# Three rope tables moved from VectorE to GpSimd in a fused transformer block, with new orders of work around them

## The diff under test

The tables of the second, third and fourth place are computed on GpSimd, those of the second and third right behind the first tile's product; the first stays on VectorE. `qT` has four buffers in place of two. ScalarE starts its two fetches in the other order. All engines' orders are changed in the first tiles and in the last three, among them the filler: 10 matmuls in place of 8 at the very start and 22 in place of 33 after it. The middle of the orders is as it was. The diff is cut to the declarations, the functions, and the orders of the first tiles:

```diff
-WARM = 8
+WARM = 10
...
+QDEEP = 4
...
-        qT = sb("qT", [P, 2, GROUPS, P])
+        qT = sb("qT", [P, QDEEP, GROUPS, P])
...
+        def rope_tables(eng, j):
+
+            eng.wait_ge(ld_trig, 32)
+            for i in range(2):
+                w = normw[:, i, :].rearrange("p (h d) -> p h d", h=NH)
+                eng.tensor_tensor(cosw[:, j, i, :].rearrange("p (h d) -> p h d", h=NH), w,
+                                  trig_s[:, j, i, 0, :].unsqueeze(1).to_broadcast([P, NH, HD]), ALU.mult).then_inc(c_rope[j], 1)
+                for a in range(2):
+                    eng.tensor_tensor(sinw[:, j, i, :].rearrange("p (h a d) -> p h a d", h=NH, a=2)[:, :, a, :],
+                                      w[:, :, HALF * (1 - a):HALF * (2 - a)],
+                                      trig_s[:, j, i, 1, HALF * a:HALF * (a + 1)].unsqueeze(1).to_broadcast([P, NH, HALF]),
+                                      ALU.mult).then_inc(c_rope[j], 1)
+
...
-                            last = pe.matmul(dst, qT[rows, t % 2, n, queries], flat[:, keys], start=True, stop=True)
+                            last = pe.matmul(dst, qT[rows, t % QDEEP, n, queries], flat[:, keys], start=True, stop=True)
...
             keep_busy(WARM, 3)
             pe.wait_ge(c_ident, 1)
             pe.wait_ge(c_zero, 1)
-            modulation_rows(0, 7)
-            modulation_T(0, 7, (m_shift_s[0], 0))
+            modulation_rows(0, 5)
             x_T(0)
-            keep_busy(5, 3)
+            keep_busy(4, 3)
+            modulation_T(0, 1)
             queries_keys(0)
             values(0, (a_hT, 0))
-            keep_busy(12, 3)
-            gate_rows(1)
+            keep_busy(10, 3)
             x_T(1, (a_v, 0))
+            gate_rows(6, (a_qk, 0))
             keep_busy(2, 3)
-            rotated_T(0)
+            rotated_T(0, (m_shift_s[0], 0))
             keep_busy(6, 3)
-            score_group(0, 0, (m_rows_s, 0))
-            queries_keys(1, (a_qk, 0))
-            modulation_rows(1, 7, (m_cols_s[0], 0))
+            queries_keys(1, (m_rows_s, 0))
+            score_group(0, 0, (m_cols_s[0], 0))
             values(1, (a_hT, 1))
-            keep_busy(3, 5, (a_k, 0), (a_q, 0))
+            scores_T(0, 1, (a_k, 0), (a_q, 0))
             score_group(0, 1)
             x_T(2, (a_v, 1))
-            keep_busy(3, 5)
             scores_T(0, 0, (a_qk, 1))
-            keep_busy(2, 5)
-            modulation_T(1, 4, (a_hT, 2))
-            scores_T(0, 1, (a_k, 0), (a_q, 0))
+            modulation_rows(1, 4, (a_hT, 2))
+            rotated_T(1, (a_exp[1], 0))
+            scores_T(0, 3)
+            score_group(1, 0)
+            modulation_T(1, 5, (a_k, 1), (a_q, 1))
+            scores_T(0, 2, (m_shift_s[1], 0))
             queries_keys(2, (a_exp[0], 0))
-            scores_T(0, 2, (m_cols_s[1], 0))
-            rotated_T(1, (a_exp[1], 0))
-            scores_T(0, 3, (m_shift_s[1], 0))
-            score_group(1, 0)
             values(2, (a_exp[2], 0))
             heads(0, 0, (a_exp[3], 0))
+            score_group(1, 1)
             heads(0, 1)
...
             def queries_T(t):
-                done(act, p_s[0], t - 2)
-                done(act, p_s[1], t - 2)
+                done(act, p_s[0], t - QDEEP)
+                done(act, p_s[1], t - QDEEP)
                 done(act, p_kq, t)
-                act.activation(qT[:, t % 2, :, :].rearrange("p n k -> p (n k)"), ps[:, B_KQ, 0:D], ACT.Identity).then_inc(a_q, 1)
+                act.activation(qT[:, t % QDEEP, :, :].rearrange("p n k -> p (n k)"), ps[:, B_KQ, 0:D], ACT.Identity).then_inc(a_q, 1)
...
+            act.dma_start(wmod_s[:, 0, 0:2 * D], wmod[0:P, 0:2 * D]).then_inc(ld_mod, 16)
             act.dma_start(xs[:, 0, 0, :], x_t[0]).then_inc(ld_x[0], 16)
-            act.dma_start(wmod_s[:, 0, 0:2 * D], wmod[0:P, 0:2 * D]).then_inc(ld_mod, 16)
             act.wait_ge(ld_c, 16)
             act.activation(ec[:, :, :], c_s[:, :, :], ACT.Exp, scale=-1.0).then_inc(m_exp, 1)
-            modulation_rows(0, 7)
-            modulation(0, 7)
+            modulation_rows(0, 5)
+            modulation(0, 1)
             hidden(0)
             squares(0)
+            queries_keys(0)
             values(0)
...
             def rope_table(j):
-
-                dve.wait_ge(ld_trig, 32)
-                for i in range(2):
-                    w = normw[:, i, :].rearrange("p (h d) -> p h d", h=NH)
-                    dve.tensor_tensor(cosw[:, j, i, :].rearrange("p (h d) -> p h d", h=NH), w,
-                                      trig_s[:, j, i, 0, :].unsqueeze(1).to_broadcast([P, NH, HD]), ALU.mult).then_inc(c_rope[j], 1)
-                    for a in range(2):
-                        dve.tensor_tensor(
-                            sinw[:, j, i, :].rearrange("p (h a d) -> p h a d", h=NH, a=2)[:, :, a, :],
-                            w[:, :, HALF * (1 - a):HALF * (2 - a)],
-                            trig_s[:, j, i, 1, HALF * a:HALF * (a + 1)].unsqueeze(1).to_broadcast([P, NH, HALF]),
-                            ALU.mult).then_inc(c_rope[j], 1)
+                rope_tables(dve, j)
...
+            x_normed(1)
+            crossed_first()
+            rotated(0)
+            gate_values()
             x_mean(2)
             x_stats(3)
-            crossed_first()
-            x_normed(1)
-            rotated(0)
-            x_mean(3)
-            gate_values()
-            rope_table(1)
             merge(0, 0)
             maximum(0, 0)
             subtract(0, 1)
             subtract(0, 0)
+            x_mean(3)
             x_normed(2)
-            x_stats(4)
             merge(0, 1)
             maximum(0, 1)
-            x_mean(4)
-            subtract(0, 2)
             rotated(1)
             subtract(0, 3)
+            subtract(0, 2)
+            x_stats(4)
+            x_mean(4)
             x_stats(5)
+            merge(1, 0)
+            maximum(1, 0)
+            subtract(1, 1)
+            subtract(1, 0)
             x_stats(6)
-            rope_table(2)
-            merge(1, 0)
             x_normed(3)
-            maximum(1, 0)
-            subtract(1, 0)
-            subtract(1, 1)
+            merge(1, 1)
+            maximum(1, 1)
+            denominators(0)
+            normalised(0)
+            subtract(1, 3)
             rotated(2)
-            denominators(0)
-            merge(1, 1)
-            normalised(0)
-            maximum(1, 1)
-            x_mean(5)
-            subtract(1, 3)
             subtract(1, 2)
             residual(0)
+            x_normed(4)
             x1_stats(0)
             x1_mean(0)
-            rope_table(3)
+            x_mean(5)
+            x_mean(6)
             x1_normed(0)
             merge(2, 0)
-            x_normed(4)
             maximum(2, 0)
+            subtract(2, 0)
...
+            def rope_table(j):
+                rope_tables(pool, j)
...
+            fills()
             x_variance(0)
             x_deviation(0)
-            fills()
             mean_squares(0)
             inverse_rms(0)
             x_variance(1)
             x_deviation(1)
             straight(0)
+            rope_table(2)
+            rope_table(1)
+            mean_squares(1)
             x_variance(2)
+            inverse_rms(1)
             x_deviation(2)
-            mean_squares(1)
-            inverse_rms(1)
+            straight(1)
             crossed(1)
-            straight(1)
+            fold_first()
+            own(0, 0)
+            previous(0, 3)
+            own(0, 3)
+            x_variance(3)
+            previous(0, 1)
             own(0, 1)
-            own(0, 0)
-            x_variance(3)
+            own(0, 2)
+            previous(0, 0)
             x_deviation(3)
-            previous(0, 0)
             mean_squares(2)
+            previous(0, 2)
+            x_variance(4)
             inverse_rms(2)
-            own(0, 2)
-            previous(0, 3)
-            previous(0, 1)
-            own(0, 3)
-            previous(0, 2)
             crossed(2)
             straight(2)
-            fold_first()
-            x_variance(4)
+            own(1, 1)
             x_deviation(4)
-            own(1, 1)
+            previous(1, 0)
             previous(1, 1)
-            previous(1, 0)
             own(1, 0)
+            own(1, 3)
             x1_variance(0)
             x1_deviation(0)
             previous(1, 3)
-            own(1, 3)
             previous(1, 2)
+            mean_squares(3)
             own(1, 2)
-            mean_squares(3)
             inverse_rms(3)
-            fold_next(0)
+            rope_table(3)
+            straight(3)
```

More of the change, by code:

```diff
@@ L470, in _ @@
-            score_group(1, 0)
             values(2, (a_exp[2], 0))
             heads(0, 0, (a_exp[3], 0))
+            score_group(1, 1)
             heads(0, 1)
-            heads_back(0, (a_oT, 0))
             x_T(3, (a_v, 2))
             scores_T(1, 0, (a_qk, 2))
-            score_group(1, 1)
-            scores_T(1, 1, (a_k, 1), (a_q, 1))
```

(194 more changed lines are left out.)

16 lines of the change are left out of this document (7 added, 9 removed).

## The computation

```python
mod = (_silu(L0_c) @ L0_wmod).reshape(L0_c.shape[0], 6, 1, -1)
sa, ca, ga, sb, cb, gb = (mod[:, 0], mod[:, 1], mod[:, 2], mod[:, 3], mod[:, 4], mod[:, 5])
ga = (2 * (ga >= 0) - 1) * jnp.maximum(jnp.abs(ga), 0.25)      # gb likewise
h = _layernorm(x) * (1 + ca) + sa
# attention: q, k = rope(rmsnorm(q, w), cos, sin), rope(rmsnorm(k, w), cos, sin)
#   rope: concatenate([x1 * c - x2 * s, x2 * c + x1 * s]), the halves of each head
#   softmax(q k^T / 4, where 0 <= q_idx - k_idx <= 127) @ v @ Wo
x = x + ga * attention(h)
h = _layernorm(x) * (1 + cb) + sb
# experts: gate = argmax(softmax(h Wg^T)); y = (h A_e^T masked by gate) Bw_e * 4 * prob_of_gate
x = x + gb * experts(h)
```

## Where the time went without the edit

| | us |
|---|---|
| time, median of 3 runs (lowest to highest) | 268.44 (268.39 to 268.46) |
| the profiled execution, its own time | 270.25 |
| its span in the profile | 268.5 |
| TensorE (PE) busy | 255.7 (95%) |
| VectorE (DVE) busy | 214.7 (80%) |
| GpSimd (POOL) busy | 169.9 (63%) |
| ScalarE (ACT) busy | 143.8 (54%) |

### Profiler output for the unedited kernel

One profiled execution on the slowest core, in us unless ns is written; L12 is line 12 of the kernel. 1 busy time (PEld: TensorE's weight loads), 2 busy tenths in 40 slices (PEclk: granted clock), 3 DMA queues, 4 the chain that ended last, 5 costly groups with the idle time before them and its releaser, 6 DMA issues. The chain is left out here.

```text
span 268.5 us, 8390 instructions
## 1 busy us (share of the span) xinstructions
PE 255.7 (95%) x3002; PEld 195.7 (73%) x3002; DVE 214.7 (80%) x439; ACT 143.8 (54%) x394; POOL 169.9 (63%) x298
## 2 busy tenths in 40 slices
PE   7989888999999999999999999999999999997995
PEld 6777565778777777878777777778787777775783
DVE  4478889998988897978889888979898979787432
ACT  2344744555556656565665665564655664633321
POOL 3053999969685567787794668676974576634210
PEclk9999999999999999999999999999999999999999
DMA  6995000000000000000000000000000000000000
GB/s 208 338 361 174 4 2 2 2 0 22 0 22 5 22 0 23 2 20 4 4 22 0 22 4 21 4 22 0 22 4 20 2 22 5 0 23 2 20 22 20
DMA packets 7256, 9.87 MB, mean 37 GB/s; under 512 B 672, under 2 KB 5936, under 8 KB 7088
## 3 DMA queue, kind: packets, MB, share of 16 engines
q1 hardware_dynamic: 6928, 8.94, 10.1%
q10 hardware_dynamic: 288, 0.39, 0.4%
HBM read 7.23 MB, written 2.11 MB: 35 GB/s over the span
## 5 line engine op out<-in xcount | busy, mean ns | idle before, releaser
L1457 POOL TENSOR_SCALAR_AFFINE_SELECT own_p<-expT 128x512 f32<-128x512 f32 x64 | 41.8, 662 | 19.4 <-ACT expT L723 19.4
L723 ACT ACTIVATE expT<-ps 128x512 f32<-128x512 f32 x64 | 37.0, 596 | 24.3 <-PE ps L273 23.5
L1451 POOL TENSOR_SCALAR_AFFINE_SELECT prev_p<-expT 128x512 f32<-128x512 f32 x48 | 32.0, 675 | 26.1 <-ACT expT L723 26.0
L278 PE MATMUL ps<-wqkv_s,hT 128*128 128x512 f32 (+1 forms) x128 | 47.2, 492 | 0.0
L1000 DVE TENSOR_TENSOR shifted<-ps,negm 128x512 f32<-128x512 f32 x64 | 43.1, 684 | 0.4
L273 PE MATMUL ps<-ident,shifted 128*128 128x128 f32 x256 | 39.1, 277 | 2.4 <-DVE x L1019 1.2
L994 DVE TENSOR_REDUCE negm<-ps 128x8 f32<-128x1024 f32 x32 | 39.1, 1222 | 2.5 <-issue 0.4
L273 PEld LDWEIGHTS ps<-ident,shifted 128*128 128x128 f32 x256 | 29.2, 141 | 9.9 <-issue 5.6
L278 PE MATMUL ps<-up_s,h2T 128*128 128x256 f32 (+2 forms) x132 | 35.9, 396 | 0.1
L988 DVE COPY_PREDICATED ps<-take_prev,ps 128x1024 f32<-128x1024 uint8 x24 | 29.4, 1225 | 8.1 <-PE ps L346 8.0
L428 PE MATMUL ps<-down_g,hmT 128*128 128x256 f32 x128 | 30.5, 381 | 0.2 <-ACT hmT L759 0.2
(11 more groups left out here) (90 smaller groups left out, 446.8 us busy)
## 6 DMA issues: line engine op xcount, KB each, us to landing
out<-obuf SPq DMA_DIRECT2D x16, 128.0 KB, 1.7
xs<-x SPq DMA_DIRECT2D x3, 512.0 KB, 9.2
wmod_s<-wmod SPq DMA_DIRECT2D x1, 1024.0 KB, 9.8
gates<-gate_rows SPq DMA_DIRECT2D x1, 1024.0 KB, 4.8
up_s<-up_t SPq DMA_DIRECT2D x1, 528.0 KB, 9.0
wqkv_s<-wqkv SPq DMA_DIRECT2D x1, 512.0 KB, 5.2
down_s<-down SPq DMA_DIRECT2D x1, 512.0 KB, 9.9
xs<-x SPq DMA_DIRECT2D x1, 384.0 KB, 7.8
```

The costliest lines, as they stand in the source:

```text
L278: last = pe.matmul(dst, lhs_t(k), rhs(k), start=(k == 0), stop=(k == parts - 1))
L723: act.activation(expT[:, c, :, :].rearrange("p h q -> p (h q)"), ps[:, B_T[c], :], ACT.Exp).then_inc(a_exp[c], 1)
L1451: pool.affine_select(out=prev_p[:, c, :, :], in_=expT[:, c, :, :], compare_op=ALU.is_ge, fill=0.0, base=-1, pattern=[[0, CH], [-1, P]], ch ...
L1457: pool.affine_select(out=own_p[:, c, :, :], in_=expT[:, c, :, :], compare_op=ALU.is_ge, fill=0.0, base=0, pattern=[[0, CH], [1, P]], chann ...
```

## Forecast, written ahead of the run

With TensorE full from 90 us, gains could come only from the ramp, where TensorE wasn't taken as the limit and VectorE was busy, and the drain. Sum: 2.6 + 1.0 - 1.0 + 0.3 = 2.9 us, so 265.6 us, range 264.0 to 268.0.

## On the chip

The kernel now needs 2.9% more time.

| | before | after |
|---|---|---|
| time, median of 6 runs (lowest to highest), us | 268.54 (268.39 to 268.83) | 278.7 (275.07 to 279.98) |
| span of the profiled execution, us | 268.5 | 273.3 |
| its own time, us | 270.25 | 275.07 |
| TensorE busy, us | 255.7 | 254.2 |
| GpSimd busy, us | 169.9 | 180.3 |

The kernel became slower: ratio 1.029, 95% interval 1.0255 to 1.0325. The ratio leaves out runs more than 1.5% above the fastest of their kernel, so it stands for less than the medians do (278.7 / 268.54 = 1.038), though here those higher runs belong to the effect. The mean granted clock of the six runs was 0.988, 0.981, 0.975 and three times 0.969 at 275.07, 276.79, 277.95 and 279.46 to 279.98 us. The profiled execution is the fastest of the six, so its trace shows less than the median lost.

A forecast was written before the change was run, and what follows sets the result against it.

The forecast's parts named there:

- the 11 removed filler matmuls, 2.6 us: TensorE, ramp: 33 filler matmuls behind the first ones become 22; at 0.24 us each, 11 fewer win 2.6 us.
- 18.65 us busy of 20: Ramp, 30 to 50 us: VectorE this busy against TensorE's 16.80 us, so TensorE was said not to be the limit.
- 1.0 us of regained idle: TensorE, 30 to 50 us: its 3.2 us of idle shrink by about 1 us.
- 6.6 us of tables moved away: Ramp: three rope tables at 2.19 us each leave VectorE, together at most 6.6 us.
- 3 us a table: GpSimd: estimated cost of a rope table; two were to fit into its 5.89 us of idle before 23.55 us.
- the 1 us that was put down for the third table: GpSimd after 23.55 us, nearly full: the third table may give back 1 us.
- the swapped first fetches: Start: they move wmod ahead of x and cancel out, with no net gain or loss.
- win 0.3 us: Drain: the new order may take 0.3 us of TensorE's 5.3 us of idle.
- The strongest way to slower: First tiles: early tables hold second root, late one fourth rotation, removed filler becomes waits; 269.6 us; chance of slower 0.07.
- twice 1 us: In the slower case: 1 us late at the second tile's root of squares and at the fourth tile's rotation.

## Review

### Why the prediction was wrong

A gain of 2.9 us to 265.6 us was forecast, with at most 268.0. The time was 278.7 us, 10.2 us over before. The main cause is idle time of TensorE in the first tiles: its waits up to 60 us grew from 6.3 to 11.1 us, and they lowered its granted clock, which alone cost 4.45 us. The other 5.65 us are lost with the clock whole as well, at the start, in the first tiles and at the end.

**Filler was counted as time won.** The prediction took the 11 removed filler matmuls, 2.6 us, straight off the time. That step failed most. With the clock whole filler had no price: with 53 filler matmuls behind the first ones the changed kernel took 273.97 to 274.38 us, and with 32 it took 273.88 and 274.31 us. The changed orders left TensorE idle for 1.25, 1.48, 1.47, 2.58 and 1.48 us in its first 31 us, and its granted clock fell to 0.50 from 28.0 to 34.6 us in the profiled execution, and more in others (mean clock 0.969 to 0.988). With filler in all five stretches, 31 matmuls more than the changed kernel had, the clock was 0.999 to 1.000 in every run and the time 274.25 us, with 0.4 us between its runs in place of 4.9. So the lowered clock is 278.7 - 274.25 = 4.45 us of the 10.2 us at the median (in the ratios, 1.029 against 1.0179). With only the longest stretch filled it stayed whole in two runs (273.9 and 274.3 us) and fell in two (277.1 and 277.4 us). The Trainium skill, "TensorE: Matmul & The Clock Gate", section "What's actually happening", has a monitor of the engine's recent activity set the clock to half or full. The levels in these traces, 0.50 and 1.00, agree, and the filled stretches show that it was activity. Filler belongs to the time only where real work waits behind it; here it kept the clock. No run took filler out of the kernel before and left its orders alone, so how the idle stretches divide between removed filler and new orders is open; with only the start changed, and one filler matmul fewer behind the first ones, the clock already fell in three of ten runs.

**VectorE was not the limit of the first tiles.** The prediction read 18.65 us busy of 20 as a limit and forecast 1.0 us of regained idle from 6.6 us of tables moved away. With the tables alone moved, the stretch from the first to the fifth tile's projections took 44.84 us, against 44.98 and 44.62 us in two traces with the tables on VectorE. VectorE's work went away and waits took its place: in the changed kernel it sat idle 2.17 us ahead of the first merge, for scores that TensorE now computed behind 1.88 us of the second tile's projections. What that order costs by itself is open, as the clock fell in every run in which it was put back. A busy engine in a chain of five engines isn't yet the one that the chain waits for.

**GpSimd's price was too low and its effect understated.** Estimated at 3 us a table, two of them took 3.5 us each and the third 3.1 us. With the tables alone moved, the 1 us that was put down for the third table was about right: it made TensorE wait 1.29 us for the fourth tile's rotation. But nothing stood against it. The move alone cost 1.9 us (270.6 against 268.68 us; ratio 1.0075, 1.0051 to 1.0098) where the terms of the prediction that belong to it gave about zero (1.0 - 1.0).

**The start was said to cancel out.** The prediction had the swapped first fetches win and lose nothing. With only the start changed the kernel took 1.9 us more where the clock stayed whole (270.47 against 268.6 us), and 270.6 us at the median of all its runs (ratio 1.0072, 1.0042 to 1.0102). The modulation's transpose now stands behind the first tile's transposes and four filler matmuls; the modulated tile comes late and the first projections wait 1.48 us for it. The prediction looked at the swapped fetches and passed over this order. The profiled execution of before would have hidden it: it was itself 1.8 us over the median, as its matmuls ran slower until about 9.8 us (ten filler records took 2.34 us where they took 1.28 us in another trace).

**The end was said to win 0.3 us.** That was to come out of 5.3 us of idle in the drain. With only the last three tiles' orders changed the kernel lost 1.7 us (270.34 against 268.68 us; ratio 1.0064, 1.0039 to 1.0089): a lead of 1.62 us over the trace of before at the twelfth result had shrunk to 0.11 us at the last. The changed kernel has the same loss: from the tenth tile's projections to the last result it took 138.22 us in both, and 136.71 us before. Here the sign was wrong, and no row stood behind the term.

With the clock whole, the changed kernel is 274.25 - 268.6 = 5.65 us over before, and the three parts measured alone make 1.9 + 1.7 + 1.9 = 5.5 us. For the start and the end the traces bear this out: the same 1.48 us wait for the modulated tile, and the same 1.5 us at the end, stand in the changed kernel. For the tables the sum is in part chance. The 1.29 us wait behind the third table is not in the changed kernel's trace, where TensorE waited for nothing from 45.5 to 60 us; there the first tiles lose their time in other waits, for scores, sums and the modulated tile. What of these comes from the tables and what from the new orders is open: the four buffers of queries and the rest of the new orders of the first tiles were not tried by themselves. Nor was the exact stretch that lowers the clock isolated, as it fell in different places in different runs.

**What held.** From 90 to 150 us TensorE was busy 59.84 us of 60 before and after, so all was decided at the two ends. The strongest way to slower was named as two early tables that hold the second tile's root of squares, a late one that holds the fourth tile's rotation, and filler turned into waits, at 269.6 us. The filler did turn into waits. The early tables held the root by 0.2 us in the changed kernel and by 1.2 us with the tables alone moved, and the late one held the rotation only in the latter. The clock was missing from this rival, and with it and the two ends the size. Its sum is not shown either: 268.5 us and twice 1 us would make 270.5 us, and 269.6 us comes out only if the 1.0 us of regained idle is still taken off.

### What to carry to other kernels

Before filler is taken out of a stretch, ask what TensorE does there in its place: idle time there can halve the clock of the work behind it, and then the times spread from run to run (275.07 to 279.98 us here). Look at the granted clock of every run first, and test an idle stretch by filling it up to just before its wait ends; that this makes a kernel faster is the proof. Take a busy share for a limit only if an experiment or the chain of waits bears it out. Price moved work by the stretch that it moves to (a table took 3.5 us in the first tiles and 3.1 us later), and check that the one profiled execution is near the median before two traces are compared.

### What the runs showed of the hardware

The clock fell though no single idle stretch in the trace was longer than 2.58 us, with matmuls in between; in the run with the new start alone it was at 0.50 from 8 to 12 us behind idle stretches of 0.75 and 1.61 us. So short stretches were enough here, though not in every execution: with only the 2.58 us stretch filled, the clock stayed at 0.999 in two runs and was 0.988 in two.

The granted clock of the profile doesn't show all of it. In the trace of before each filler matmul record took 421 ns at 7.8 to 9.8 us, and 275 ns in another trace with the same code, with 1.00 in both.

VectorE's small operations slow down beside GpSimd's tables. The same three instructions, before (nothing on GpSimd) and with the tables alone moved:

```profile
17.86 0.19 DVE L938 TENSOR_SCALAR gsgn<-graw 128x128 f32<-128x128 f32 x1
17.97 0.28 DVE L939 SCALAR_TENSOR_TENSOR gtmp<-graw 128x128 f32<-128x128 f32 x1
18.28 0.23 DVE L942 TENSOR_SCALAR gtmp<-gtmp 128x128 f32<-128x128 f32 x1
```

```profile
16.71 0.38 DVE L938 TENSOR_SCALAR gsgn<-graw 128x128 f32<-128x128 f32 x1
17.02 0.83 DVE L939 SCALAR_TENSOR_TENSOR gtmp<-graw 128x128 f32<-128x128 f32 x1
17.88 0.36 DVE L942 TENSOR_SCALAR gtmp<-gtmp 128x128 f32<-128x128 f32 x1
```

0.28 us became 0.83 us, and 0.19 became 0.38; in the second trace GpSimd was busy with the tables from 14.79 to 22.62 us. The Trainium skill, "SBUF — State Buffer", section "Who interferes with whom", says that a VectorE instruction with two SBUF inputs contends with a GpSimd instruction that reads SBUF, and that the loser waits. The 0.83 us agree, as that instruction reads two tiles in SBUF. The one of 0.38 us reads a single tile, and no run shows what slows it. Moving work from VectorE to GpSimd so takes some of the gain back while both run.
